# Changing the order of the pairs in the late stage of a two-layer sparse graph-attention kernel

### What does this kernel compute?

```python
h = jnp.maximum(_layernorm(x, axis=-1), 0.0)
x = x + _L0_gnn_ref(h, adj, weight, weight_a1, weight_a2)   # one head
h = jnp.maximum(_layernorm(x, axis=-1), 0.0)
x = x + _L1_gnn_ref(h, adj, W, a)                           # four heads of 32
return x

def _L1_gnn_ref(x, adj, W, a):
    Wh = (x @ W).reshape(n, NUM_HEADS, HEAD_DIM)
    f_src = jnp.einsum('nhd,d->hn', Wh, a_src)
    f_dst = jnp.einsum('nhd,d->hn', Wh, a_dst)
    e = f_src[:, :, None] + f_dst[:, None, :]
    e = jnp.where(e > 0, e, NEG_SLOPE * e)
    e = jnp.where((adj != 0)[None, :, :], e, -jnp.inf)
    alpha = jax.nn.softmax(e, axis=-1)
    out = jnp.einsum('hij,jhd->ihd', alpha, Wh).reshape(n, OUT_DIM)
```

### Which lines change?

The late stage walks the pairs in a fixed list, `by_rows`: pairs 12 to 25 (six gathers), then 26 to 31 (four), then 0 to 11 (eight). GpSimd, ScalarE, TensorE, VectorE and the stores all follow it; tail buffers, double buffers and semaphore counts go by the place in the list instead of the pair's number. The stores' loop, rolled before, is written out.

```diff
     def late_rows(a):
         return 2 * (GATHERS - early_slots(a // 2))
 
+    by_rows = sorted(range(NG), key=lambda a: (late_rows(a) == late_rows(0), -late_rows(a), a))
+    late_at = {a: i for i, a in enumerate(by_rows)}
+
+    def turn_of(layer, a):
+        return NG + late_at[a] if layer else a
+
     assert all(2 * j + 1 < seen_pairs(j) for j in range(STREAM_EARLY))
     assert all(early_slots(j) < DIRECT for j in range(STREAM_EARLY)) and 0 < STREAM_EARLY < EARLY
     assert all(early_slots(j) <= early_slots(j + 1) <= DIRECT for j in range(EARLY - 1))
...
             return rows.rearrange("p (k t c) -> p k t c", k=k, t=QUAD)
 
         def tail_rows(a):
-            b, k = a % TAIL_BUFS, DIRECT - early_slots(a // 2)
+            b, k = late_at[a] % TAIL_BUFS, DIRECT - early_slots(a // 2)
             if b < tail_here:
                 rows = shared[:, b * tail_w:(b + 1) * tail_w]
             else:
...
                             sp.wait_ge(out_stored, 16 * (tile + 1))
                             sp.sem_inc(sp_passed, 1)
             with sp.Else():
-                with sp.Fori(0, NG) as g:
-
-                    sp.wait_ge(x1_ready, NG + g + 1)
+                for g in by_rows:
+
+                    sp.wait_ge(x1_ready, turn_of(1, g) + 1)
                     sp.dma_start(out_pt[:, both(g), :], x_sb[:, both(g), :]).then_inc(out_stored, 16)
                 sp.wait_ge(out_stored, 16 * NG)
 
...
 
                 d = early_slots(a // 2)
                 direct, blocks = tail_rows(a)
-                if a >= TAIL_BUFS:
-                    pool.wait_ge(sums_ready, NG + a - TAIL_BUFS + 1)
+                if late_at[a] >= TAIL_BUFS:
+                    pool.wait_ge(sums_ready, turn_of(1, a) - TAIL_BUFS + 1)
                 for s in range(2):
                     for k in range(d, GATHERS):
                         to = direct[:, s, k - d, :] if k < DIRECT else blocks[:, BLOCKS * s + k - DIRECT, :]
                         nc.gpsimd.indirect_dma_start(
                             to, None, tables[1],
                             bass.IndirectOffsetOnAxis(ap=idx_all[:, 2 * a + s, k:k + 1], axis=0))\
-                            .then_inc(tail_landed[a % TAIL_BUFS], 16)
+                            .then_inc(tail_landed[late_at[a] % TAIL_BUFS], 16)
 
             for m in range(NG - LAG + 1):
                 gather_first(m)
...
             with pool.If(dense > 0):
                 pool.wait_ge(flag_ready, 1)
             with pool.Else():
-                for a in range(NG):
+                for a in by_rows:
                     gather_late(a)
 
 
...
             with act.Else():
                 for j in range(STREAM_EARLY, EARLY):
                     early_exps(j)
-                load_picks(NG, 0, 0, True)
-                for a in range(NG):
-                    if a > 0:
-                        load_picks(NG + a, a, a % 2, True)
-                    if a > 1:
-                        residual(1, a - 2, a % 2)
+                for i, a in enumerate(by_rows):
+                    load_picks(NG + i, a, i % 2, True)
+                    if i > 1:
+                        residual(1, by_rows[i - 2], i % 2)
                     exps(1, a)
-                residual(1, NG - 2, 0)
-                residual(1, NG - 1, 1)
+                residual(1, by_rows[-2], 0)
+                residual(1, by_rows[-1], 1)
 
 
         @block.tensor
...
 
             def sum_rows(layer, a):
 
-                u = layer * NG + a
-                to = sum2[a % 2]
+                u = turn_of(layer, a)
+                to = sum2[u % 2]
                 if layer == 0:
                     direct, blocks = gath[:, a % L0_BUFS], packed[:, a % L0_BUFS]
                 else:
...
                     nc.tensor.matmul(to[:, s, :], ident[:, :], own[:, s, :], start=False, stop=False)
                     pe.wait_ge(packed_weighted, 2 * u + s + 1)
                     for k in range(BLOCKS):
-                        done = nc.tensor.matmul(to[:, s, :], pick[a % 2][:, s, 1, k, :],
+                        done = nc.tensor.matmul(to[:, s, :], pick[u % 2][:, s, 1, k, :],
                                                 blocks[:, BLOCKS * s + k, 0:D], start=False,
                                                 stop=(k == BLOCKS - 1))
                 done.then_inc(sums_ready, 1)
...
                     dve.wait_ge(rows_landed[b], 16 * 2 * GATHERS * (a // L0_BUFS + 1))
                     blocks_of = packed[:, b]
                 else:
-                    b = a % TAIL_BUFS
-                    dve.wait_ge(tail_landed[b], 16 * sum(late_rows(c) for c in range(b, a + 1, TAIL_BUFS)))
+                    b = late_at[a] % TAIL_BUFS
+                    dve.wait_ge(tail_landed[b],
+                                16 * sum(late_rows(c) for c in by_rows[b:late_at[a] + 1:TAIL_BUFS]))
                     blocks_of = tail_rows(a)[1]
                 f_dst = blocks_of[:, :, F_DST:F_DST + heads]
                 shape = [P, 2 * BLOCKS, PACKED, heads]
...
             def add_late(a):
 
                 d = early_slots(a // 2)
-                dve.wait_ge(probs_ready, NG + a)
+                dve.wait_ge(probs_ready, turn_of(1, a))
                 if d < DIRECT:
                     f_src = own_f(F_SRC, MAXH, a)
                     f_dst = tail_rows(a)[0][:, :, :, F_DST:F_DST + MAXH].rearrange("p s k h -> p s h k")
...
```

More of the change, by code:

```diff
@@ L682, in exps @@
                 heads = HEADS[layer]
-                act.wait_ge(scores_ready, layer * NG + a + 1)
+                act.wait_ge(scores_ready, turn_of(layer, a) + 1)
                 to = score[:, :, 0:heads, first_slot(layer, a):]
@@ L713, in residual @@
             def residual(layer, c, b):
-                act.wait_ge(sums_ready, layer * NG + c + 1)
+                act.wait_ge(sums_ready, turn_of(layer, c) + 1)
                 act.sem_inc(act_passed, 1)
@@ L1106, in _ @@
                 send_back(NG, 0, HEADS[1])
[L1107 to L1110, removed]
+                for i, a in enumerate(by_rows):
+                    send_probs(NG + i, i % 2, HEADS[1])
+                    if i + 1 < NG:
+                        send_back(NG + i + 1, (i + 1) % 2, HEADS[1])
                     sum_rows(1, a)
@@ L1230, in add_packed @@
                 heads = HEADS[layer]
-                dve.wait_ge(back_in_psum, layer * NG + a + 1)
+                dve.wait_ge(back_in_psum, turn_of(layer, a) + 1)
                 f_dst = (ps_late if layer else ps_back)[:, :, :, 0:heads].rearrange("p s r h -> p s h r")
@@ L1272, in row_total @@
                 lo = first_slot(layer, a) + layer
-                dve.wait_ge(exps_ready, layer * NG + a + 1)
+                dve.wait_ge(exps_ready, turn_of(layer, a) + 1)
                 if layer == 1:
@@ L1297, in normalise @@
                 if layer + a > 0:
-                    dve.wait_ge(weighted, 2 * (layer * NG + a))
+                    dve.wait_ge(weighted, 2 * turn_of(layer, a))
                 nc.vector.tensor_tensor(prob[:, :, 0:heads, lo:], score[:, :, 0:heads, lo:],
@@ L1306, in place_probs @@
                 heads = HEADS[layer]
-                dve.wait_ge(prob_in_psum, layer * NG + a + 1)
+                dve.wait_ge(prob_in_psum, turn_of(layer, a) + 1)
                 at = place[:, blocks(a), :].unsqueeze(2).to_broadcast([P, 2 * BLOCKS, heads, PACKED])
@@ L1348, in weigh_late @@
                 hd = D // MAXH
-                dve.wait_ge(probs_ready, NG + a + 1)
+                dve.wait_ge(probs_ready, turn_of(1, a) + 1)
                 for k in range(DIRECT - d):
@@ L1353, in weigh_late @@
                                             .to_broadcast([P, 2, MAXH, hd]), ALU.mult)
-                dve.wait_ge(sums_ready, NG + a)
+                dve.wait_ge(sums_ready, turn_of(1, a))
                 nc.vector.tensor_tensor(own[:, :, :].rearrange("p s (h d) -> p s h d", h=MAXH),
@@ L1362, in weigh_blocks @@
                 rows = of_pair[:, :, 0:D].rearrange("p k (h d) -> p k h d", h=MAXH)
-                dve.wait_ge(packed_w_ready, NG + a + 1)
+                dve.wait_ge(packed_w_ready, turn_of(1, a) + 1)
                 nc.vector.tensor_tensor(rows, rows, packed_w[:, :, :].unsqueeze(3)
@@ L2038, in _ @@
                         summed.add_up(k)
-                for a in range(NG):
+                for i, a in enumerate(by_rows):
                     take_late(a)
-                    if a > 0:
-                        finish_blocks(a - 1)
-                        weigh_late(a - 1)
+                    if i > 0:
+                        finish_blocks(by_rows[i - 1])
+                        weigh_late(by_rows[i - 1])
                     late_scores(a)
                     late_probs(a)
-                finish_blocks(NG - 1)
-                weigh_late(NG - 1)
+                finish_blocks(by_rows[-1])
+                weigh_late(by_rows[-1])
 def kernel(x, adj, L0_gnn_weight, L0_gnn_weight_a1, L0_gnn_weight_a2, L1_gnn_W, L1_gnn_a):
```

### Where does the old version spend its time?

One profiled execution on the slowest core, in us unless ns is written; L12 is line 12 of the kernel. 1 busy time (PEld: TensorE's weight loads), 2 busy tenths in 40 slices (PEclk: granted clock), 3 DMA queues, 4 the chain that ended last, 5 costly groups with the idle time before them and its releaser, 6 DMA issues.

```text
span 1186.4 us, 17843 instructions
## 1 busy us (share of the span) xinstructions
PE 864.2 (73%) x4448; PEld 631.3 (53%) x4448; DVE 696.3 (59%) x3393; ACT 593.5 (50%) x1748; POOL 650.5 (55%) x663
## 2 busy tenths in 40 slices
PE   0776697787877787787877787765551577788787
PEld 0552254564545455454654455544541567788776
DVE  7134546655654765666577766775536554566675
ACT  2771446676676767666666766665331111122221
POOL 1000444354345335455656777777776777777771
PEclk9985568878788878977788868865575776676787
DMA  8799999999999999999999999942122233332331
GB/s 287 282 362 391 411 397 402 384 411 388 388 408 391 393 398 409 398 388 396 394 384 405 394 383 373 393 155 46 41 56 49 63 68 69 66 72 67 73 75 34
DMA packets 86433, 324.57 MB, mean 274 GB/s; under 512 B 16897, under 2 KB 41814, under 8 KB 53568
## 3 DMA queue, kind: packets, MB, share of 16 engines
q1 hardware_dynamic: 49328, 277.65, 59.4%
q0 software_dynamic: 20544, 37.84, 12.5%
q10 hardware_dynamic: 16464, 7.98, 2.6%
HBM read 316.02 MB, written 12.85 MB: 277 GB/s over the span
## 4 chain that ended last, share of the span: by engine, by line
DMA 32%; PE 24%; POOL 19%; issue 11%; ACT 8%; DVE 5%; ACTq 0%; SPq 0%; DVEq 0%; POOLq 0%
DMA ring<-adj 31%; PE ps_code L1006 10%; POOL shared L547 8%; POOL ring L547 7%; PE ps_sum L949 3%; PE ps_sum L954 3%; POOL shared L514 2%; PE ps_move L929 2%; ACT shared L637 1%; POOL ring L533 1%; ACT shared L700 1%; PE ps_sum L951 1%; PE ps_sum L945 1%; PE ps_h L909 1%; PE ps_h L973 1%
## 5 line engine op out<-in xcount | busy, mean ns | idle before, releaser
L514 POOL DMA_INDIRECT shared<-table,idx_all x320 | 319.9, 1000 | 390.8 <-DVE idx_all L1640 300.3
L1006 PE MATMUL ps_code<-ring,fold_w 128*128 128x512 fp8e5 x1024 | 349.2, 474 | 90.1 <-DMA ring<-adj 89.1
L1006 PEld LDWEIGHTS ps_code<-ring,fold_w 128*128 128x128 fp8e5 x1024 | 104.3, 115 | 235.6 <-issue 192.3
L547 POOL DMA_INDIRECT shared<-table,idx_all x108 | 107.2, 992 | 37.0 <-issue 37.0
L1585 DVE COPY keys<-ps_h 128x2 f32<-128x2 f32 x32 | 5.1, 160 | 200.3 <-PE ps_h L965 200.3
L533 POOL DMA_INDIRECT early_buf<-table,idx_all x80 | 89.7, 1121 | 40.8 <-issue 23.5
L547 POOL DMA_INDIRECT ring<-table,idx_all x96 | 93.0, 969 | 29.3 <-issue 29.3
L677 ACT ACTIVATE pick<-shared 128x1024 f32<-128x1024 uint8 x64 | 67.1, 1048 | 69.6 <-PE ps_sum L954 69.6
L685 ACT ACTIVATE score<-score 128x34 f32<-128x34 f32 (+3 forms) x64 | 17.2, 269 | 168.2 <-DVE score L1266 167.9
L949 PE MATMUL ps_sum<-shared,ident 128*128 128x128 f32 x464 | 90.7, 341 | 8.3 <-DVE own L1355 7.9
L663 ACT ACTIVATE code_sb<-ps_code 128x512 f32<-128x512 f32 x64 | 38.1, 595 | 111.8 <-PE ps_code L1006 111.8
(11 more groups left out here) (212 smaller groups left out, 1968.6 us busy)
## 6 DMA issues: line engine op xcount, KB each, us to landing
ring<-adj SPq DMA_DIRECT2D x256, 1024.0 KB, 9.2
shared<-table,idx_all POOLq DMA_INDIRECT x428, 2.6
table<-tab ACTq DMA_DIRECT2D x16, 264.0 KB, 17.1
out<-x_sb SPq DMA_DIRECT2D x32, 128.0 KB, 2.0
table<-tab ACTq DMA_DIRECT2D x27, 132.0 KB, 10.0
ring<-table,idx_all POOLq DMA_INDIRECT x132, 2.6
early_buf<-table,idx_all POOLq DMA_INDIRECT x80, 5.8
table<-tab SPq DMA_DIRECT2D x5, 132.0 KB, 2.1
```

The costliest lines, as they stand in the source:

```text
L514: nc.gpsimd.indirect_dma_start(to, None, tables[0][0:N, :], bass.IndirectOffsetOnAxis(ap=idx_all[:, 2 * m + s, k:k + 1], axis=0), bounds_c ...
L547: nc.gpsimd.indirect_dma_start(to, None, tables[1], bass.IndirectOffsetOnAxis(ap=idx_all[:, 2 * a + s, k:k + 1], axis=0))\
L1006: done = nc.tensor.matmul(ps_code[:, s, :], fold_w[:, fold, :], ring8[:, slot, k, :, 0], start=(fold == 0), stop=(fold == FOLDS - 1))
```

### How long did it take before?

| | |
|---|---|
| median of 3 runs | 1189.42 us (1188.73 to 1190.27) |
| the profiled execution: time, span | 1188.16 us, 1186.4 us |
| busy over the span | PE 73%, DVE 59%, ACT 50%, GpSimd 55% |
| late stage, 1000 to 1020 us: busy of 20 us | PE 14.68, DVE 9.88, ACT 3.27, GpSimd 15.21 |
| 1140 to 1160 us | PE 15.79, DVE 14.31, ACT 6.07, GpSimd 15.17 |
| 1160 to 1187 us (27 us) | PE 19.09, DVE 13.90, ACT 4.32, GpSimd 1.41 |

### What was predicted before the run?

The prediction took GpSimd's gathers, one every 1.25 us, to bound the late stage, the last still over near 1161.7 us. A tail of 9.7 + 1.1 + 2.6 + 4.7 + 2.8 = 20.9 us, 3.8 shorter, gave 1185.5 us, range 1182.0 to 1189.0.

### Did it help?

Run time stayed within half a per cent, down by 0.32%.

The changed kernel takes 1185.88 us against 1189.53 us, medians of 14 runs each; the ratio is 0.9968 (95% interval 0.9953 to 0.9983). That is 3.65 us, 0.3%, faster.

The account below looks back on a forecast made before the run.

Parts of the forecast that it names:

- The tail as a sum: Behind the last gather: 9.7 + 1.1 + 2.6 + 4.7 + 2.8 = 20.9 us, 3.8 us shorter than 24.7 us.
- The 1.1 and the 2.8: In the new tail: 1.1 us to move the last pair's probabilities, 2.8 us from the last copy's start to the end.
- The backlog is gone by the end: End of the late stage: with eight-gather pairs last, supplied every 10 us, the backlog should be gone well before the end.
- the strongest counter-case: Late stage: VectorE and TensorE carry backlog through the eight-gather pairs, 6 to 7 us stay, about 1192 us; no own chance.
- the start of the stage: Start of late stage: VectorE is late with early sums, but six-gather pairs need no buffer before it catches up.
- a gather stage of constant length: GpSimd in the late stage: all 204 gathers kept, one every 1.25 us, the last over near 1161.7 us as before.
- the forecast 1185.5 us: Whole kernel: 1185.5 us, range 1182.0 to 1189.0; faster by over 0.2% 0.64, within 0.2% 0.28, slower 0.08.

### Why was the prediction right, and where a step of it missed?

The main cause: in the late stage a pair of tiles needs 8, 6 or 4 gathers. With the four-gather pairs last, GpSimd delivers a pair every 5.1 us and the engines behind need 6.4 us on average for each, so when the last gather is over a backlog is still to be worked off; with eight-gather pairs last there is none. In the traces the time behind the last gather, called the tail here, fell from 24.7 us to 20.9 us (20.7 us in a second trace of the change), and the kernel became 3.65 us faster, from 1189.53 us to 1185.88 us, ratio 0.9968 (0.9953 to 0.9983).

The backlog can be seen to grow in the trace of the kernel before. Its last six-gather pair and its last two four-gather pairs, with VectorE's first instruction on the rows of the first and the last of these three:

```profile
1130.16 0.94 POOL L547 DMA_INDIRECT shared<-table,idx_all  x1 [0.30 <-issue]
...
1133.22 0.38 DVE L1206 TENSOR_TENSOR back<-place,shared 128x208 f32<-128x208 bf16 x1 [1.86 <-DMA shared<-table,idx_all]
...
1137.41 0.30 ACT L685 ACTIVATE score<-score 128x120 f32<-128x120 f32 x1 [3.53 <-DVE score L1266]
...
1168.61 0.30 ACT L685 ACTIVATE score<-score 128x112 f32<-128x112 f32 x1 [4.03 <-DVE score L1266]
...
1169.94 0.37 DVE L1206 TENSOR_TENSOR back<-place,shared 128x208 f32<-128x208 bf16 x1
```

VectorE waited 1.86 us for the rows of the last six-gather pair, whose exponential stands 6.3 us behind its last gather (1131.10 to 1137.41), and for the rows of none of the six four-gather pairs: their exponentials stand 8.3, 9.1, 10.5, 11.5, 12.3 and 13.8 us behind. TensorE's clock is not the main cause: from 1154.4 to 1166.4 us its granted clock was 1.00, the upper of its two levels (2.4 GHz), and two exponentials there still came 6.0 us apart (1156.68 and 1162.66). The last step, 6.9 us, falls mostly where the granted clock was 0.50, the lower level (1166.4 to 1174.4 us, after 4 us in which TensorE was busy for 3.0). No engine is full either: from 1158.4 to 1166.4 us TensorE was busy for 6.2 of 8 us and VectorE for 5.5, each waiting in turn for the other's results.

**The tail as a sum.** The prediction was that the new tail would be 20.9 us: 9.7 until the sums of the pair before the last are ready, 1.1 to move the last pair's probabilities, 2.6 for VectorE's weighing, 4.7 for TensorE's sums, 2.8 to the end. The trace after has the whole at 20.88 us. Its terms: TensorE begins to move the probabilities 9.84 us after the last gather (1164.42 to 1174.26), takes 1.24, VectorE's chain is 2.58 (1175.54 to 1178.12), the sums run from there to the copy in 4.53 (1178.12 to 1182.65), and 2.65 follow. No term is off by more than 0.2 us. It held because the large terms were read where the old kernel already worked in the new state: its eight-gather pairs in the early part of the late stage, with no backlog. The 1.1 and the 2.8 were read from the old last pair instead. That the sum is within 0.02 us is luck: two terms missed by 0.14 us up and two by 0.17 and 0.15 us down.

**The backlog is gone by the end.** This was the step with the strongest counter-case, that an eight-gather pair takes over 10 us to digest and carries the backlog through, for about 1192 us. It does not: behind a backlog two eight-gather exponentials followed in 6.0 and 6.7 us, the second already after a wait of 0.44 us for its rows, and the third came at the pace of its gathers (9.9 us). Two such pairs are enough. With two eight-gather pairs alone moved to the end, and all else in the old order, the kernel took 1183.46 us, ratio 0.9954 (0.9938 to 0.9970), with a tail of 21.65 us.

**Only the end matters.** The prediction gave the start of the stage no share, and none was seen. With the sixes first and the fours still last the kernel took 1189.41 us (ratio 1.0006, 0.9994 to 1.0019), with a tail of 25.5 us, and with the new code in the old order 1188.89 us (ratio 0.9995, 0.9978 to 1.0011), with 24.5 us. GpSimd was never held by a tail buffer: its six waits on sums after the change were 0.3 us each, like the pause ahead of any gather.

**The step that missed in the traces: a gather stage of constant length.** The prediction kept the last gather near 1161.7 us, taking the gathers as 1.25 us each whatever the order. In the two traces of the change it was over at 1164.42 and 1162.19 us. From the first late gather to the end of the last they took 264.3 and 263.3 us in the two traces of the change, against 262.1, 261.8 and 261.9 us in three traces with the fours last, so 1.2 to 2.5 us of the 3.8 us stand against a longer stage in these traces. The excess is in single gathers that take longer than their usual 0.94 us: those over 1.0 us cost 2.2 us more in the first trace of the change than in that of the kernel before (9.7 against 7.5, counting what each took above 0.945 us), which is all that its gather stage is longer. They lie where VectorE weighs rows, that is, multiplies them by their probabilities. Two from the timeline of the change, the first while the four-gather pairs are worked, with VectorE's weighing around them:

```profile
1034.42 0.94 POOL L553 DMA_INDIRECT shared<-table,idx_all  x1 [0.30 <-issue]
...
1035.57 0.69 DVE L1369 TENSOR_TENSOR ring<-ring,packed_w 128x512 f32<-128x512 f32 x1
1035.66 1.41 POOL L553 DMA_INDIRECT shared<-table,idx_all  x1 [0.30 <-issue]
1036.17 0.42 DVE L1360 TENSOR_TENSOR own<-tab,prob 128x256 f32<-128x256 f32 x1
...
1037.38 0.94 POOL L553 DMA_INDIRECT shared<-table,idx_all  x1 [0.30 <-issue]
...
1137.18 0.69 DVE L1369 TENSOR_TENSOR ring<-ring,packed_w 128x512 f32<-128x512 f32 x1
...
1137.65 1.04 POOL L553 DMA_INDIRECT ring<-table,idx_all  x1 [0.30 <-issue]
```

The gather that began 0.1 us after the start of VectorE's weighing took 1.41 us instead of 0.94; the one that began 0.5 us after it, near the end of that instruction, took 1.04 us. In this trace 22 of the 49 gathers after 912 us that overlap VectorE's weighing took over 1.0 us, and 1 of the other 148. All 22 are among the 28 that began while a weighing instruction ran; where the gather ran first and the weighing began inside it, none of 21 was long. The Trainium skill, page "SBUF — State Buffer", section "Who interferes with whom", says that a VectorE instruction with two SBUF inputs contends with a GpSimd instruction that reads SBUF; the weighing has two such inputs, the gather takes its indices from a tile in SBUF (idx_all), and these counts agree with contention. The new order does not make more of these meetings: 28 and 29 gathers began inside a weighing instruction in the two traces of the change, and 28 in each of the three with the fours last. More of them ran long (22 and 21, against 17, 15 and 18); whether the order does that is not shown. The time lost in long gathers after 912 us was 5.8 and 4.8 us in the two traces of the change and 4.3, 3.1 and 4.4 us in the three with the fours last, a difference about as large as the scatter between executions.

The medians, 3.65 us apart here and 4.2 us on the chip of the experiments, are close to the full 3.8 us of the tail; how much of the longer stage they contain stays open. The traced executions with the fours last were 1.4, 2.9 and 2.1 us shorter than the medians of their kernels, those of the change 1.1 us longer and 0.5 us shorter, so the traces side by side understate the gain, and what the median executions with the fours last spend more is not located. If the longer stage belongs to the order, the nearness of the forecast 1185.5 us to the measured 1185.88 us is in part luck.

### What carries over to other kernels?

When one engine feeds a chain in pieces of uneven size, what counts at the end is the backlog behind the last delivery: place last some piece that arrives more slowly than it is digested, and count its own extra work against the backlog that it removes (here 7.4 us removed, 3.7 us added). Two such pieces did it; no difference clear of the noise came from the order ahead of them. The new tail can be read from the old trace, in a stretch where the kernel already works without a backlog.

### What did the runs show of the hardware?

A gather that GpSimd begins while VectorE weighs rows, with both inputs in SBUF, often takes longer, and the more of VectorE's instruction is left, the longer. In the change's trace, beside the 0.69 us weighing at L1369, a gather took 1.41 us instead of 0.94 with 0.60 us of it left, 1.33 with 0.52, 1.16 with 0.35 and 1.04 with 0.22; beside a longer instruction of the early sums one took 2.51 us:

```profile
902.64 1.75 DVE L1437 TENSOR_TENSOR ring<-ring,code_rest 128x1536 f32<-128x1536 f32 x1
...
902.69 2.51 POOL L553 DMA_INDIRECT shared<-table,idx_all  x1 [0.30 <-issue]
```

A gather that was already running when a weighing began was not long in any of the six traces (none of 141 after 912 us). Over the late stage the gathers over 1.0 us cost 9.7 us of GpSimd's time after the change and 7.5 us before (the sum of what each took above 0.945 us), on the engine that bounds the stage.
